# Expert tiles: the next tile's rows are normalised and copied aside at the head of the tile

### Which function is being tuned?

```python
def ffn(x, router_w, expert_fc, expert_proj):
    logits = jnp.einsum('btd,ed->bte', x, router_w)
    probs = jax.nn.softmax(logits, axis=-1)
    expert_ids = jnp.argmax(probs, axis=-1)
    mask = jax.nn.one_hot(expert_ids, E, dtype=x.dtype)
    h = jnp.einsum('btd,edh->ebth', x, expert_fc)
    h = jnp.square(jax.nn.relu(h))
    out_e = jnp.einsum('ebth,edh->ebtd', h, expert_proj)
    return jnp.einsum('ebtd,bte->btd', out_e, mask)

x = x + mixer(layernorm(x), ...)          # x: (2, 2048, 256) float32
x = x + ffn(layernorm(x), router_w, expert_fc, expert_proj)   # fc, proj: (8, 256, 1024)
```

### Which lines change?

ScalarE copies the next tile's rows aside ahead of its weight casts and of the tile's four relu and square pairs, where before it did so behind them. VectorE normalises the same rows ahead of the tile's four squares, where before it did so after the third. The wait for the previous tile's result moves along with the copy. GpSimd's program is as it was: its next fetch still waits for both.

```diff
@@ ScalarE, tile(t)
+                act.wait_ge(s_res, t + 1)
+                keep(t + 1)
                 if split:
                     act.wait_ge(s_pj, t + 1)
                 for n in range(HP):
...
                     relu(n)
                     square(n)
-                act.wait_ge(s_res, t + 1)
-                keep(t + 1)
                 high_x(t + 1)
@@ VectorE, tile(t)
+                dve.wait_ge(s_xet, t + 1)
+                prepare(t + 1)
                 for n in range(HP):
                     square(n)
                     low_square(n)
-                    if n == 2:
-                        dve.wait_ge(s_xet, t + 1)
-                        prepare(t + 1)
                 low_x(t + 1)
```

### Where does the old version spend its time?

How to read it: one execution, slowest core, us unless ns; L and a number is a source line. 1 busy time by engine, 2 the same in 40 slices (tenths; PEclk the granted TensorE clock), 3 DMA queues, 4 the chain that set the end, 5 groups by cost and what they waited for, 6 DMA issues and landing times.

```text
span 438.7 us, 8930 instructions
## 1 busy us (share of the span) xinstructions
PE 387.5 (88%) x2901; PEld 359.7 (82%) x2902; DVE 263.8 (60%) x534; ACT 212.2 (48%) x409; POOL 235.6 (54%) x247
## 2 busy tenths in 40 slices
PE   4699999999999138699999999999999999999980
PEld 2398999867777128699999899999999899999980
DVE  2777574236778873365666665765666766576660
ACT  2265765214444200565655847545655844664440
POOL 3283666314344146656873777753773783676331
PEclk9999999769999755899999999999999999999996
DMA  7930000000211720134331143341341152102111
GB/s 222 364 131 2 1 0 1 1 1 0 81 46 73 266 125 12 39 120 146 130 137 44 29 162 115 120 156 37 130 140 39 36 194 85 31 25 61 32 39 22
DMA packets 13727, 37.28 MB, mean 85 GB/s; under 512 B 2572, under 2 KB 8079, under 8 KB 11664
## 3 DMA queue, kind: packets, MB, share of 16 engines
q1 hardware_dynamic: 9648, 26.90, 17.1%
q0 software_dynamic: 4064, 10.20, 8.2%
HBM read 28.53 MB, written 9.60 MB: 87 GB/s over the span
## 4 chain that ended last, share of the span: by engine, by line
PE 72%; issue 8%; DVE 6%; ACT 6%; POOL 3%; DMA 2%; DVEq 1%; SPq 0%; POOLq 0%; ACTq 0%
PE bank L692 20%; PE bank L693 18%; PE bank L694 18%; PE bank L697 6%; ACT wh L637 3%; PE bank L890 2%; DVE gate L1188 2%; ACT gate L645 2%; PE bank L770 2%; POOL wh L430 2%; PE bank L736 2%; PE bank L819 2%; DMA rows<-x_in_dram 1%; DVE bank L1201 1%; PE bank L767 1%
## 5 line engine op out<-in xcount | busy, mean ns | idle before, releaser
L692 PE MATMUL bank<-xe_h,wl 128*128 128x256 f32 x320 | 91.4, 286 | 2.8 <-DVE xe_l L1194 1.8
L692 PE MATMUL bank<-wh,hid_l 128*128 128x256 f32 x320 | 91.6, 286 | 0.0
L693 PE MATMUL bank<-xe_l,wh 128*128 128x256 f32 x320 | 90.7, 283 | 0.0
L694 PE MATMUL bank<-xe_h,wh 128*128 128x256 f32 x320 | 90.6, 283 | 0.0
L693 PE MATMUL bank<-wl,hid_h 128*128 128x256 f32 x320 | 89.8, 281 | 0.0
L694 PE MATMUL bank<-wh,hid_h 128*128 128x256 f32 x320 | 89.8, 281 | 0.0
L645 ACT ACTIVATE gate<-bank 128x512 f32<-128x512 f32 x80 | 47.6, 596 | 77.9 <-PE bank L694 77.1
L1201 DVE SCALAR_TENSOR_TENSOR bank<-bank,gate 128x512 f32<-128x512 f32 x80 | 55.9, 699 | 44.2 <-ACT gate L645 44.0
L382 POOL TENSOR_TENSOR wl<-wraw,wh 128x1024 fp32r<-128x1024 f32 x28 | 67.2, 2424 | 1.2 <-ACT wh L637 1.0
L692 PEld LDWEIGHTS bank<-xe_h,wl 128*128 128x128 f32 x320 | 61.7, 193 | 4.0 <-DVE xe_l L1194 2.0
L694 PEld LDWEIGHTS bank<-xe_h,wh 128*128 128x128 f32 x320 | 61.6, 193 | 0.0
(11 more groups left out here) (190 smaller groups left out, 722.5 us busy)
## 6 DMA issues: line engine op xcount, KB each, us to landing
wraw<-fc_dram SPq DMA_DIRECT2D x8, 1024.0 KB, 4.8
wraw<-proj_dram SPq DMA_DIRECT2D x8, 1024.0 KB, 5.1
x_rows<-rows SPq DMA_DIRECT2D x4, 1064.0 KB, 4.2
rows<-x_in_dram SPq DMA_DIRECT2D x8, 512.0 KB, 7.3
fetched<-x_rows,id_in POOLq DMA_INDIRECT x44, 2.9
out_dram<-gate,id_out POOLq DMA_INDIRECT x40
place_s<-place_dram SPq DMA_DIRECT2D x1, 264.0 KB, 6.4
w_gate_s<-w_gate_dram SPq DMA_DIRECT2D x1, 256.0 KB, 6.3
```

The source lines that it names most:

```text
L692: pe.matmul(dst, lhs[1], rhs[0], start=start, stop=False)
L693: pe.matmul(dst, lhs[0], rhs[1], start=False, stop=False)
L694: return pe.matmul(dst, lhs[0], rhs[0], start=False, stop=stop)
```

### What were the times without the change?

| what | value |
|---|---|
| time, median of 3 runs | 442.35 us (439.51 to 443.19) |
| the profiled execution's own time | 440.44 us |
| its span in the profile | 438.7 us |
| PE (TensorE matmuls) busy | 387.5 us, 88% |
| DVE (VectorE) busy | 263.8 us, 60% |
| POOL (GpSimd) busy | 235.6 us, 54% |
| ACT (ScalarE) busy | 212.2 us, 48% |
| PE's share of the chain that ended last | 72% |

### What was predicted before the run?

TensorE was taken to bound the kernel from 180 to 428 us, its matmuls 0.12 us apart. The terms -4.6 + 4.5 + 1 gave about +0.9 us, so 443.2 us, with a range of 438.5 to 447.

### What happened to the run time?

The edit cost 4.3% of the run time.

The change made the kernel slower: 459.65 us (458.75 to 462.19, median of five runs) against 441.64 us, a ratio of 1.0426 with a 95% interval of 1.0393 to 1.046. The profiled execution took 462.19 us with a span of 460.5 us, 21.8 us longer than the span of before. One execution of the kernel before (1264.71 us) and one of the kernel with short subtractions (2028.57 us) were in a slower state and stay out of the medians and ratios given here.

The account below looks back on a forecast made before the run.

Parts of the forecast that it names:

- The wait that the change removes: TensorE's transposes of the next tile's rows wait for VectorE's normalisation, 4.6 us in six first tiles; this goes.
- The new wait in first tiles: Result, copy and cast delay relu 1.15 us; the first projection waits 0.55 to 0.7 us in seven tiles, 4 to 5 us.
- The cost behind first tiles: VectorE and ScalarE work in order, so a late fetch holds up a whole tile at its head; 1 to 2 us.
- The strongest way to the other side: Copy overlaps the cast and fetches have landed, hiding the projection's new wait: 437.8 us; faster by over 1% had chance 0.12.

### Why was the prediction wrong?

The kernel took 459.65 us where 443.2 with a range of 438.5 to 447 was forecast. The main cause: the normalisation at the head of a tile runs beside GpSimd's weight subtraction in the tile behind each first tile of an expert, where VectorE's two instructions take 2.1 to 3.4 us and not 0.73, and all squares of the tile queue behind them. TensorE's first projection then waits about 2 us, and in five of six such tiles its granted clock falls behind the wait. The six tiles grew from 70.6 to 91.3 us. With the rows fetched sooner and the long subtractions gone from there they took 70.9 us and the kernel 441.94 us; with the rows fetched sooner alone it stayed at 459.41 us, with the long subtractions gone alone it was 455.65 us, as the rows then came late.

**The wait that the change removes, 4.6 us.** Right: TensorE's wait for the normalised rows at the transposes, up to 0.9 us in each of six first tiles, is gone.

**The new wait in first tiles, 0.55 to 0.7 us.** Right in kind, too large in size. The prediction added result, copy and cast before the first relu, found the first projection 0.55 to 0.7 us late in each of seven tiles, and put 4.5 us into its sum. By the starts of the matmuls the waits were 0.2 to 0.7 us in six of them, 2.9 us in all, and these six first tiles went from 77.2 to 75.7 us. Tile 0, the first of the loop, stood in the next term too, as the tile that waits longest for late rows. VectorE did wait 3.47 us for them there and the tile lost 1.3 us, but its first projection did not wait: the granted clock was 0.81 in this tile, and 0.87 before.

**The cost behind first tiles, 1 to 2 us.** This step failed. The prediction saw that a late fetch would hold up a whole tile, since both engines work in order, and priced nothing else (1 us in its sum). The six tiles grew by 20.8 us. Three terms stand in its place.

- It took the normalisation at its usual duration. Its slow form was in the trace of before: that kernel normalised in first tiles, beside the first two subtractions, and the very wait of 4.6 us that the change was to remove came from there. The timeline of the kernel before shows it:

```profile
271.02 4.82 POOL L382 TENSOR_TENSOR wl<-wraw,wh 128x1024 fp32r<-128x1024 f32 x2
...
274.52 1.80 DVE L1188 TENSOR_SCALAR gate<-fetched 128x256 f32<-128x256 f32 x2
```

  The two instructions end at 276.32, half a microsecond behind the subtraction's end at 275.84. In 0.73 us they would have ended at 275.25, when the last matmul ahead of the transposes started (275.23). So by these rows the transposes' wait, which the prediction read as one for order, was one for GpSimd. The change moved the normalisation from beside the first two subtractions to beside the last two, in the next tile, where not four transposes but the whole tile's squares stand behind it. With the last two subtractions cut to 64 columns the two instructions took 0.75 us in the same place.

  The Trainium skill has this as a rule, in "SBUF — State Buffer", section "SBUF: two separate sides": VectorE in a mode that uses both ports, and GpSimd, share a pair of ports under an exclusive lock, and who comes second is blocked. The trace agrees in kind: with the rows fetched sooner one VectorE instruction stood for 3.38 us and ended at 293.13, behind the subtractions' end at 292.97. That it is this lock and no other hold is not shown by a run. VectorE's additions of the result, which read PSUM too, took 0.69 us beside the same subtraction. In "VectorE: DVE Perf Modes", section "The perf-mode tier table", the Trainium skill lets an fp32 tensor_scalar within SBUF run at twice the rate and a tensor_tensor only at the plain one, which fits that only the normalisation was held.
- The rows did land late, as feared, and VectorE was idle for 0.2 to 1.6 us in the six tiles. But the wait for the rows and the wait for the subtraction run side by side, and the subtraction ended later. With the rows fetched some 5 us sooner VectorE started 1.0 us sooner in the tile, ended at the same point of it, and the time was 459.41 us. With the subtractions short and the rows late it was 455.65 us; there the next load of weights started while the rows were on their way, and VectorE waited 10.9 us for rows in the six tiles against 6.3 us in the change, so that figure is more than the late rows cost in the change itself. In a tile where VectorE waited 0.81 us for them, close to the 0.91 us of the same tile in the change, the length was 12.53 us against 11.94 before.
- The clock had no term; the prediction read all matmuls of the loop as 0.12 us apart. In five of the six tiles the matmuls behind the wait start 0.21 us apart and not 0.12, at the lower of the clock's two levels. These five lost 8.2 us beyond the 12.5 us of waits.

**The strongest way to the other side**, 437.8 us with the new wait hidden, did not occur: with the change, in an expert's first tile, ScalarE's copy started at 277.54 and took 0.62 us, the cast started at 278.06, and the first projection waited 0.57 us. What did occur, slower by over 1%, had a chance of 0.18; the only cost that the prediction named behind first tiles was late rows.

**What the halves cost.** With ScalarE's copy at the head alone the kernel took 452.67 us, with VectorE's normalisation there alone 479.58 us. The second is slower than the whole change since the fetch then waits for the copy at the end of the tile, so that the rows come late in nearly every tile. The halves don't add up: each is held back by the rows that the other releases late.

### What carries over to other kernels?

Before an instruction of an engine that works in order is moved to the head of a loop, look what runs on GpSimd there, and read the instruction's own duration at both places: a spread from 0.4 to 1.5 us for one and the same shape is a sign that something holds it. Ask also what queues behind it at the new place: a held instruction ahead of four transposes cost up to 0.9 us, ahead of a tile's squares it cost 2 us and mostly the clock. When two things hold up the same instruction, taking one away can show little; here only the run without both brought the time back.

### What did the runs show of the hardware?

- A VectorE instruction held back by GpSimd did not get in between two subtractions that followed each other at once. With the whole change and the fetch issued ahead of the subtractions it started at 289.75, the third subtraction went from 288.20 to 290.62, and the instruction ended only behind the fourth, at 293.13. The Trainium skill's rule in "SBUF — State Buffer", section "SBUF: two separate sides", is that the pair is held for one whole instruction; here the hold lasted over the boundary of two.
- Whether the granted clock falls behind a wait doesn't hang on the wait's length alone. With the change, waits of 1.95 to 2.27 us were followed by the lower clock in five tiles, and one of 1.97 us in tile 14 was not. With the normalisation at the head alone, waits of about 3 us in three tiles (3, 6 and 8) left the clock at its upper level.
- Rows of a fetch can land later when a load of weights starts behind it. In the kernel with short subtractions the median was 2.9 us after the issue; in the five tiles where a load of 1 MB started 1.6 us behind the fetch it was 3.4, 3.5, 5.0, 5.2 and 6.1 us. What made it 3.4 in one and 6.1 in another, no run shows.
